# Moving casts, squares and scalings to ScalarE and sums to GpSimd in a two-layer transformer block, with a new order of work

**Profiler page.** How to read it: one execution, slowest core, us unless ns; L and a number is a source line. 1 busy time by engine, 2 the same in 40 slices (tenths; PEclk the granted TensorE clock), 3 DMA queues, 4 the chain that set the end, 5 groups by cost and what they waited for, 6 DMA issues and landing times.

```text
span 1174.9 us, 20203 instructions
## 1 busy us (share of the span) xinstructions
PE 1046.8 (89%) x7224; PEld 532.6 (45%) x7346; DVE 880.1 (75%) x2167; ACT 695.9 (59%) x860; POOL 214.1 (18%) x389
## 2 busy tenths in 40 slices
PE   2489869888999899989999899988999999989997
PEld 1323324433454455434554455433464435546554
DVE  2398987898789877897778877888768874687633
ACT  1247647447864766557665677545756783574644
POOL 7310221202321111220220211220110230110100
PEclk9579979989999999999999999999999999999999
DMA  3470027306070415006060233205042005050000
GB/s 87 88 136 1 10 43 116 68 1 108 2 118 1 84 34 98 21 1 108 11 118 1 46 64 67 61 1 108 1 73 47 1 11 107 1 100 19 2 1 18
DMA packets 215376, 58.15 MB, mean 49 GB/s; under 512 B 203881, under 2 KB 215278, under 8 KB 215278
## 3 DMA queue, kind: packets, MB, share of 16 engines
q1 hardware_dynamic: 215278, 56.85, 26.4%
HBM read 4.40 MB, written 2.10 MB: 6 GB/s over the span
## 4 chain that ended last, share of the span: by engine, by line
PE 67%; DVE 12%; issue 9%; ACT 7%; POOL 1%; DVEq 1%; SPq 1%; POOLq 0%; DMA 0%; another core or an unknown queue 0%; ACTq 0%
PE pv L1071 14%; PE small L1026 12%; PE wide L1053 12%; PE wide L1115 11%; DVE neg_max L859 6%; PE small L1127 4%; PE small L978 3%; ACT probs L699 3%; PE wide L1000 3%; PE small L1029 2%; PE small L1040 2%; PE wide L1056 2%; DVEq L753 1%; ACT q_t L690 1%; PE small L1010 1%
## 5 line engine op out<-in xcount | busy, mean ns | idle before, releaser
L859 DVE TENSOR_REDUCE neg_max<-small 128x1 f32<-128x512 f32 (+3 forms) x1024 | 545.5, 582 | 119.2 <-PE small L1029 64.7
L699 ACT ACTIVATE probs<-wide 128x1024 f32<-128x1024 f32 (+3 forms) x512 | 421.1, 865 | 167.7 <-PE wide L1053 70.9
L1026 PE MATMUL small<-k_t,q_t 128*128 128x512 bf16 (+3 forms) x932 | 291.1, 352 | 41.3 <-DVE neg_max L859 33.7
L1053 PE MATMUL wide<-q_t,k_t 128*128 128x512 bf16 (+3 forms) x994 | 263.6, 342 | 14.1 <-ACT probs L699 8.0
L1071 PE MATMUL pv<-probs,v_one 128*32 128x512 f32 (+3 forms) x2048 | 229.6, 525 | 3.9 <-ACT probs L699 2.6
L1026 PEld LDWEIGHTS small<-k_t,q_t 128*128 128x128 bf16 x1024 | 96.6, 99 | 250.7 <-DVE neg_max L859 97.7
L1053 PEld LDWEIGHTS wide<-q_t,k_t 128*128 128x128 bf16 x1024 | 93.0, 98 | 108.7 <-ACT probs L699 45.9
L618 POOL CAST q_tok<-neg_max 128x16 bf16<-128x16 f32 x64 | 17.6, 276 | 524.9 <-DVE neg_max L859 524.9
L1029 PE MATMUL small<-mask_qk,id_b 128*128 128x128 bf16 x512 | 106.1, 220 | 2.1 <-issue 0.2
L690 ACT ACTIVATE q_t<-small 128x1024 bf16<-128x1024 bf16 x64 | 65.4, 1023 | 66.3 <-PE small L1040 66.2
L1056 PE MATMUL wide<-mask_kq,id_b 128*128 128x128 bf16 x512 | 100.3, 220 | 0.4
(11 more groups left out here) (136 smaller groups left out, 1034.0 us busy)
## 6 DMA issues: line engine op xcount, KB each, us to landing
x<-in_L_attn_z_dram SPq DMA_DIRECT2D x8, 256.0 KB, 2.9
k_t<-k_tok SPq DMA_TRANSPOSE x128, 3.4
out_dram<-x SPq DMA_DIRECT2D x8, 256.0 KB, 2.3
q_t<-q_tok SPq DMA_TRANSPOSE x64, 3.4
room<-in_L_ffn_e_l_dram SPq DMA_DIRECT2D x2, 256.0 KB
room<-in_L_ffn_e_up_dram SPq DMA_DIRECT2D x2, 128.0 KB
room<-in_L_ffn_e_w_dram SPq DMA_DIRECT2D x2, 128.0 KB
room<-in_L_ffn_e_l_dram SPq DMA_DIRECT2D x2, 128.0 KB
```

Source lines behind the costliest of these rows:

```text
L699: nc.scalar.activation(probs[:, step % RING, 2 * half:2 * half + 2, c0:], bank[:, :, c0:], ACT.Exp).then_inc(free, 1)
L859: ins = nc.vector.tensor_reduce(neg_max[:, SET[s, layer], qb, h:h + 1], bank[:, 0:width], AX.X, ALU.max, negate=True)
L1026: ins = nc.tensor.matmul(bank[:, 0:width], q_t[SET[s, layer]][:, h // 2, P * qb:P * (qb + 1)], k_t[SET[s, layer]][:, h % 2, h // 2, 0:widt ...
L1053: ins = nc.tensor.matmul(bank[:, k, c0:], k_t[SET[s, layer]][:, k, pair, P * kb:P * (kb + 1)], q_t[SET[s, layer]][:, pair, c0:], start=Tru ...
```

**Timings so far.**

- Median time (1178.34 to 1179.4): 1178.36 us
- Profiled execution, its own time: 1176.64 us
- Its span in the trace: 1174.9 us
- Mean granted TensorE clock: 0.964
- Busy: TensorE (PE): 1046.8 us, 89%
- Busy: VectorE (DVE): 880.1 us, 75%
- Busy: ScalarE (ACT): 695.9 us, 59%
- Busy: GpSimd (POOL): 214.1 us, 18%

**Computes.**

```python
x = x + attn(layernorm(x))           # z = layernorm(x); returns z + softmax(q k^T / sqrt(8)) v @ w_proj + b
x = x + ffn(layernorm(x))            # ffn on x = layernorm(x):
    h = rms(x) * n1_w
    q, k = rms(heads(h @ wq.T)) * qn_w, rms(heads(h @ wk.T)) * kn_w     # 16 heads of 8 channels
    ao = causal_softmax(q k^T / sqrt(8)) v @ wo.T;  ao[:, :, :32] = 0;  x = x + ao
    xf = rms(x) * n2_w
    probs = softmax(xf @ gate_w.T);  wts = top-2 of probs, renormalised
    o0 = gelu(xf @ e0_up.T) @ e0_down.T
    o1 = silu(xf @ e1_w1.T) * (xf @ e1_w2.T) @ e1_down.T
    o2 = gelu(gelu(gelu(xf @ e2_l1.T) @ e2_l2.T) @ e2_l3.T) @ e2_l4.T
    o3 = gelu(gelu(xf @ e3_down.T) @ e3_up.T) @ e3_out.T
    moe = sum of wts[:, e] * o_e;  moe[:, :, :32] = 0;  return x + moe
```

**Modification.**

- ScalarE makes the sums of squares of the two RMS norms (`Square` with `accum_out`) and applies them; before, VectorE did both with batch statistics.
- ScalarE reads the q, k bank twice: in layer one to the bfloat16 part 1 and to `qk`, in layer two to the squares and to `qk`. It also makes part 1 in layer two and part 2 in both. VectorE keeps the subtraction between them.
- In layer two only k is scaled, by the product of the weights of q and k.
- GpSimd clears the maximum columns and makes the third part of q, behind its work for k.
- The down projection fills both banks of a wide buffer with two token blocks; VectorE multiplies them by the expert weights into a scratch tile (a piece of `h_l2`), and GpSimd adds the four experts and the residual, in three operations.
- `SWITCH`, `AHEAD`, `FEED` and `FIRST` get new values, and `FIRST` has entries by layer or index too.

```diff
-AHEAD = 0.2
-FEED = {"dve": 100.0, "act": 0.0}
+AHEAD = 0.8
+FEED = {"dve": 300.0, "act": 200.0}
-SWITCH = 3.0
-FIRST = {'score': 1, 'route': -202, 'parts_in_rows': 25, 'load': 0, 'expert': -201, ...}
+SWITCH = 12.0
+FIRST = {"apply": -220, "att_t": 154, "down": -13, "expert": -212, "group_out": -25, "head_rms": 123, ...,
+         ("apply", 0): 59, ("apply", 1): -119, ..., ("values", 1): -269}
+        scaled = flat(hid["h_l2"])[:, 0:2 * EXPERTS * OUTC].rearrange("p (k e n) -> p k e n", k=2, e=EXPERTS)

 # gpsimd
+                if name == "down":
+                    k = args[0]
+                    if k == 0:
+                        pool.wait_ge(sum_ready, s + 1)
+                    freed(pool, ("down", s, k))
+                    out2 = x1[s % X1][:, 2 * k:2 * k + 2, KEPT:]
+                    add(scaled[:, :, 0:2, :], scaled[:, :, 0:2, :], scaled[:, :, 2:4, :])
+                    pool.drain()
+                    add(scaled[:, :, 0, :], scaled[:, :, 0, :], scaled[:, :, 1, :])
+                    pool.drain()
+                    add(out2, out2, scaled[:, :, 0, :]).then_inc(down_ready, 1)
...
+                    nc.gpsimd.memset(rows[:, :, :, MAX_ROW:MAX_ROW + 2], 0.0)
+                    nc.gpsimd.tensor_tensor(rows[:, :, :, 4 * HD:5 * HD], <rest of q>, <part2 of q>, ALU.subtract)

 # scalar
+                elif name == "stats":
+                    for k in range(BLOCKS):
+                        ins = nc.scalar.activation(n[w - 2][:, k, :], y[s % 2][:, k, :], ACT.Square, scale=float(D) ** -0.5,
+                                                   accum_out=ms2[w][:, k:k + 1])
+                elif name == "apply":
+                    for k in range(BLOCKS):
+                        ins = nc.scalar.activation(n[w - 2][:, k, :], y[s % 2][:, k, :], ACT.Copy, scale=rstd[w][:, k:k + 1])
...
-                    nc.scalar.activation(qk[:, :, :, :], flat(bank[:, :, :]).rearrange("p (t a n) -> p a t n", a=2, n=D),
-                                         ACT.Copy).then_inc(free, 1)
+                    made = flat(bank[:, :, :]).rearrange("p (t a n) -> p a t n", a=2, n=D)
+                    if layer:
+                        nc.scalar.activation(rest[:, :, :, :], made, ACT.Square)
+                    else:
+                        nc.scalar.activation(part1[:, :, :, :], made, ACT.Copy).then_inc(f1_ready[0], 1)
+                    nc.scalar.activation(qk[:, :, :, :], made, ACT.Copy).then_inc(free, 1)
+                elif name == "part1":
+                    act.wait_ge(q_scaled, s + 1)
+                    nc.scalar.activation(part1[:, :, :, :], qk[:, :, :, :], ACT.Copy).then_inc(f1_ready[1], 1)
+                elif name == "part2":
+                    act.wait_ge(rest_ready[layer], s + 1)
+                    nc.scalar.activation(part2[:, :, :, :], rest[:, :, :, :], ACT.Copy).then_inc(f2_ready[layer], 1)

 # vector
-                        nc.vector.tensor_tensor(sq, qk_all, qk_all, ALU.mult)
-                        settle()
...
-                        nc.vector.tensor_tensor(both, both, qk_w[:, :, :].unsqueeze(2).broadcast_to([P, 2, BLOCKS * HEADS, HD]), ALU.mult)
+                        nc.vector.tensor_tensor(keys, keys, qk_w[:, :].unsqueeze(1).broadcast_to([P, BLOCKS * HEADS, HD]), ALU.mult)
...
-                    nc.vector.tensor_copy(f1, qk_all)
-                    nc.vector.tensor_copy(f2, r).then_inc(parts_ready[layer], 1)
-                    nc.vector.memset(q_tok[SET[s, layer]][:, :, :, MAX_ROW:MAX_ROW + 2], 0.0)
-                    nc.vector.tensor_tensor(q_tok[SET[s, layer]][:, :, :, 4 * HD:5 * HD], <rest of q>, <part2 of q>, ALU.subtract)
...
-                    for e in range(EXPERTS):
-                        ins = nc.vector.scalar_tensor_tensor(
-                            out=x1[s % X1][:, k, KEPT:], in0=bank[:, OUTC * e:OUTC * (e + 1)], scalar=wts[:, k, e:e + 1],
-                            in1=x1[s % X1][:, k, KEPT:], op0=ALU.mult, op1=ALU.add)
+                    nc.vector.tensor_tensor(scaled, bank[:, :, 0:EXPERTS * OUTC].rearrange("p k (e n) -> p k e n", e=EXPERTS),
+                                            wts[:, 2 * k:2 * k + 2, :].unsqueeze(3).broadcast_to([P, 2, EXPERTS, OUTC]), ALU.mult)

 # tensor
-                    for e, (at, source) in enumerate(((E0_DN, "h_e0"), (E1_DN, "h_e1"), (E2_DN, "h_l3"), (E3_DN, "h_e3"))):
-                        ... one small bank, tokens P * k to P * (k + 1), k from 0 to 3
+                    for b in range(2):
+                        tokens = slice(P * (2 * k + b), P * (2 * k + b + 1))
+                        ... one wide buffer, bank b, k from 0 to 1
```

More of the change, by code:

```diff
@@ L109, in tasks @@
                           ("dve", ("project", s, 1)))[w]
-                do("dve", ("stats", s, w), 1.5, source, chain("apply", w))
-                do("pool", ("stats", s, w), 2.2 if w >= 3 else 1.5, ("dve", ("stats", s, w)))
+                if w < 3:
+                    do("dve", ("stats", s, w), 1.5, source, chain("apply", w))
+                else:
+                    do("act", ("stats", s, w), 1.1, source, past("pe", "norm_t", s, w - 2))
+                do("pool", ("stats", s, w), 1.5, ("dve" if w < 3 else "act", ("stats", s, w)))
                 taken = (past("pool", "res1", s), past("pe", "norm_t", s, 0), past("pool", "project", s, 1, back=2),
                          past("pe", "norm_t", s, 1), past("pe", "norm_t", s, 2))[w]
-                do("dve", ("apply", s, w), 1.2, ("pool", ("stats", s, w)), taken,
-                   past("dve", "apply", s, 4, back=2) if w == 2 else None)
+                do("dve" if w < 3 else "act", ("apply", s, w), 1.2 if w < 3 else 1.0, ("pool", ("stats", s, w)), taken,
+                   past("act", "apply", s, 4, back=2) if w == 2 else None)
             do("pool", ("res1", s), 2.6, ("dve", ("apply", s, 1)), chain("stats", 2))
@@ L132, in tasks @@
             do("act", ("route", s, 0), 0.22, ("dve", ("route", s, 0)), table="exp")
-            do("dve", ("route", s, 1), 3.2, ("act", ("route", s, 0)), past("dve", "down", s, BLOCKS - 1))
+            do("dve", ("route", s, 1), 3.2, ("act", ("route", s, 0)), past("dve", "down", s, 1))
             needs = {4: 2, 5: 3, 6: 4}
@@ L140, in tasks @@
                 else:
-                    do("act", task, 0.6 if u == 3 else 1.0, ("pe", task), past("pe", "down", s, BLOCKS - 1), give=task, table="gelu")
-            for k in range(BLOCKS):
+                    do("act", task, 0.6 if u == 3 else 1.0, ("pe", task), past("pe", "down", s, 1), past("pool", "down", s, 1) if u == 4 else None, give=task, table="gelu")
+            for k in range(2):
                 task = ("down", s, k)
[L144 to L148, removed]
+                do("pe", task, 3.7, ("dve", ("expert", s, 1)), *(("act", ("expert", s, u)) for u in (5, 6, 7)),
+                   ("pe", ("down", s, k - 1)) if k else None, ("dve", ("route", s, 1)), ("act", ("expert", s, 6)), take="wide")
+                do("dve", task, 1.0, ("pe", task), ("dve", ("route", s, 1)), ("pool", ("down", s, k - 1)) if k else None, give=task)
+                do("pool", task, 2.4, ("dve", task), ("pool", ("project", s, 1)))
+            do("sp", ("store", s), 0.5, ("pool", ("down", s, 1)))
     def preparation(self, s, layer, past):
@@ L161, in preparation @@
         do("pe", ("qk", s, layer), 1.75, ("act", ("norm_t", s, layer)), prior("dve", "part1"), take="wide")
-        do("act", ("qk", s, layer), 1.0, ("pe", ("qk", s, layer)), prior("dve", "part1"), give=("qk", s, layer))
+        do("act", ("qk", s, layer), 2.0, ("pe", ("qk", s, layer)), prior("dve", "part1"), prior("act", "parts_in_rows"),
+           prior("pool", "parts_in_rows"), give=("qk", s, layer))
         do("pe", ("v", s, layer), 1.0, ("act", ("norm_t", s, layer)), same_set("pe", "values", STEPS - 1), take="small")
@@ L166, in preparation @@
         if layer:
-            for n, cost in enumerate((2.8, 3.4, 2.6)):
-                do("dve", ("head_rms", s, n), cost, ready, prior("pool", "parts_in_rows"), prior("dve", "part2"))
+            for n, cost in enumerate((1.6, 3.4, 2.0)):
+                do("dve", ("head_rms", s, n), cost, ready)
                 ready = ("dve", ("head_rms", s, n))
-        do("dve", ("part1", s, layer), 2.0, ready, prior("act", "parts_in_rows"), prior("pool", "parts_in_rows"), prior("dve", "part2"))
-        do("dve", ("part2", s, layer), 1.6, ("dve", ("part1", s, layer)), same_set("sp", "rows", 1),
+            do("act", ("part1", s, 1), 1.0, ready, prior("pool", "parts_in_rows"))
+            ready = ("act", ("part1", s, 1))
+        do("dve", ("part1", s, layer), 1.3, ready, prior("act", "part2"), prior("pool", "parts_in_rows"))
+        do("act", ("part2", s, layer), 1.0, ("dve", ("part1", s, layer)))
+        do("act", ("parts_in_rows", s, layer), 2.7, ("act", ("part2", s, layer)), same_set("sp", "rows", 1),
            same_set("pe", "max_rows", GROUPS - 1))
```

(115 more changed lines are left out.)

37 lines of the change are left out of this document (16 added, 21 removed).

**Estimate beforehand.** TensorE sets the pace, so only idle time can be won: early idle 20 us, clock 4, later idle 5, less 2 at the end and 5 given back, 22 us net: 1156 us, range 1138 to 1172.

**After the run.** Run time went down by 3.6%.

The changed kernel takes 1136.46 us (1135.75 to 1136.65) against 1178.35 us: a ratio of 0.9644, 95% interval 0.9627 to 0.9661, 42 us less (medians of four runs each). The profiled execution's span fell by 40.0 us, from 1174.9 to 1134.9.

A forecast was written before the change was run, and what follows sets the result against it.

The forecast's parts named there:

- The pace: TensorE, busy 143.54 of 150 us from 300 to 450 us, sets the pace; its matmuls stay, only idle time can be won.
- The early part: TensorE's idle time from 75 to 300 us, 30.7 us: two thirds won, 20 us, plus 4 us from better clock.
- The later part: TensorE's idle time from 300 to 1050 us, about 5%: only 5 us won, as ScalarE is then fuller.
- the sum over idle time: Whole kernel: early idle 20 us, clock 4, later idle 5, less 2 at the end and 5 given back: 22 us net.
- VectorE's relief: Casts, square, third part, scaling, statistics, normalisations and down accumulation leave VectorE: together about 117 of 880 us.
- ScalarE and GpSimd: Work taken over from VectorE: ScalarE gains some 79 us, reaching 66% of the span; GpSimd about 45, from 18%.
- The 5 us set aside for longer chains and held wide banks: 5 us given back for longer chains between engines and for the down projection holding both wide banks.
- The end: After the last multiply, three chained GpSimd adds, up to 1.28 us each for 512 columns, cost 2 us.
- The other side: New ScalarE passes precede exponentials; half the added 79 us shows, early idle gives 25 back: 1192 us; slower 0.11.

**Why the forecast had the sign right and the size too small.**

The main cause: the moved work and an order planned for it, together. VectorE has about 11 us less to do per sequence (98.7 against 109.7 us between two layer-two projections, the tasks that end a sequence's second attention), and in the new order TensorE's weight loads wait less for the other engines: a sequence takes 126 us in place of 135. Neither half does it alone. With the moved work under the old settings the kernel took 1207.65 us, 29 more than before; with new settings but the old division of work 1167.37 and 1178.28 us; with the moved work and settings searched in the same way, none of them the change's, 1144.76 us. The last 8 us are the change's own settings.

Which waits went is in part open. In one sequence, the weight loads waited 6.5 us in place of 8.8 for VectorE's score maxima, but 2.1 in place of 8.8 for ScalarE's exponentials and copies of transposed queries, though ScalarE had 10 us more to do. With the old order kept and VectorE's work merely left out, 70.5 us of it, the waits for maxima fell to 7.2 us, those for ScalarE rose to 9.7, and the sequence got only 1.3 us shorter. So a lighter VectorE is not by itself the gain there; which move or setting took the waits for ScalarE away was not tested alone. It also differs by order: with the moved work and the other new settings it was the maxima that were waited for much less, 60.9 us in the whole run against 97.7.

**The pace.** The forecast said that TensorE sets the pace, that its matmuls stay, and that only its idle time, put at 5% of the later run, can be won. This step failed. The number of matmuls did stay, but their busy time did not: on the mean of three sequences it fell from 127.5 to 122.5 us, more than the idle time (7.1 to 2.9 us), while the weight loads stayed at 65 to 66 us. So part of "busy", in which the ends of matmuls are modelled, could be won too. The waits of the weight loads were the rows to read: 163.1 us for maxima, exponentials and copied queries in the whole run before, 119.2 after. They are no measure of the gain in us, though: with the old division under new settings they fell to 137.5 and 135.5, for a gain of 11 us and of none. The Trainium skill (Perfetto Trace Analysis, Identifying the Most-Contended Engine) says that matmul busy time is no good measure of how close TensorE is to its limit, and names the weight loads' busy share, beside the share of peak arithmetic, in its place. The trace agrees: over the whole run, matmul busy time fell by 24.2 us with the same matmuls, and weight-load busy time stayed (532.6 and 533.7 us, 45% of the span before).

**The early part.** Forecast 20 us of idle time and 4 us from the clock before 300 us; by the first layer-two projection, at 297.6 in place of 310.4 us, 12.8 had come, about half. The clock did recover, from 0.92 to 0.97 between 150 and 300 us, but TensorE's idle time up to that projection fell by only 2.3 us (74.3 to 72.0).

**The later part.** Forecast 5 us, because idle time was small and ScalarE fuller. Idle time from 300 to 1050 us was 45.9 of 750 us, 6%; what came between the first and the last layer-two projection was 31.7 us (819.8 to 788.1), 27.3 of them in three sequences. This term, sized from matmul idle time, is the one that missed. The early part gave 11 us less than forecast and this one 27 more, so by luck the two errors cancelled in part: 12.8 and 31.7 us, less 4.5 at the end, make the 40.0 of the span. The time ended 1.5 us below the range.

**What was at hand.** The planner's own lengths for the two kernels, 1140.8 and 1086.6 us, could be had from their code before any run. Their difference, 54 us, is nearer to the 42 us measured than the 22 that the sum over idle time gave.

**VectorE's relief.** Forecast 117 of 880 us; measured 91.8. The listed operations left as reckoned (the multiplies at 957 ns against an estimated 930), but the score maxima took 7.6 us more and one normalisation 6.3 us more. Most of the rest is overlap of neighbouring instructions, which busy time counts once: the groups of VectorE add up to 928.1 us before and 825.6 after, 102.5 less. How much VectorE's time is worth differed by order and amount: 70.5 us taken off it with the old order kept gave 18 us, and 158 us put back on it with the changed order kept cost 158 us (the granted clock fell too, from 0.974 to 0.927).

**ScalarE and GpSimd.** Forecast 79 us more on ScalarE, measured 74.8; the forecast names 32 passes, but the passes it lists are 40, and its 79 needs these. GpSimd: forecast 45, measured 36.9. The 5 us set aside for longer chains and held wide banks do not show in the waits for exponentials, 39.7 us against 45.9 before.

**The end.** Forecast 2 us for the chained sums on GpSimd. From the start of the last weight load of the down projection to the end it was 4.6 us before and 6.7 after: right. The whole stretch behind the last layer-two projection grew by 4.5 us.

**The other side.** The forecast named new ScalarE passes ahead of exponentials in a fixed order, 1192 us. This is close to what the moved work does under the old settings: 1207.65 us, with weight loads waiting 69.3 us for exponentials (45.9 before) and 111.9 for maxima (97.7). The waits for exponentials did grow as named, by 23.4 us; those for maxima, which this rival did not name, grew by 14.2. The settings decide whether this shows.

**What to carry to other kernels.**

Where engines run fixed orders, look for a stall where it is taken: in the waits of weight loads, per repeated unit of work and by the engine waited for, and not in matmul idle time alone. Here, work taken off an engine was worth little until the order was planned for it (18 us of 70.5), and moved work under the old settings lost 29 us; so judge a move and its order together, and treat the old division with the same effort before the gain is put down to either. Where a planner is part of the kernel, read its own length first.

**What the runs showed of the hardware.**

A VectorE normalisation can stand still while GpSimd works. Of the 128x128 scalings of z to n, the median stayed at 340 to 346 ns, but their mean rose from 339 ns (longest 347) to 544 ns (longest 1314) in the changed kernel. One such place in the changed kernel, first VectorE's rows, then GpSimd's:

```profile
273.28 2.08 DVE L867 TENSOR_SCALAR n<-z,mv,rstd 128x128 f32<-128x128 f32 x4
275.29 0.25 DVE L928 RECIPROCAL rec<-small 128x16 f32<-128x16 f32 x1
```

```profile
273.44 0.21 POOL L650 MEMSET q_tok<- 128x128 bf16 x1
273.61 1.16 POOL L651 TENSOR_TENSOR q_tok<-rest,part 128x512 bf16<-128x512 f32 x1
```

Four scalings that take 340 ns each elsewhere need 2.08 us here. One of them lasts from 273.54 to 274.85 us, until 0.08 us after GpSimd's operation ends at 274.77. The Trainium skill (SBUF — State Buffer, "SBUF: two separate sides") has a lock that would do this: VectorE, in its faster two-port modes, and GpSimd share a pair of ports, and the one that starts first holds it for its whole instruction. The trace fits that, but no run tests it alone. By the group's totals it cost 6.3 us of VectorE time, while the scalings of x to y, slowed before already, took 1.7 us less (20.6 to 18.9). Where work falls in time matters, not only who does it: GpSimd has the third part of q in the kernel with the moves under the old settings too, and there the mean is 381 ns; with the old division under the second new settings, where VectorE keeps that part, it is 451.

A square with a running sum on ScalarE is two instructions: each of the 64 squares took 304 ns, and reading the sum out 194 ns. The second is nearly hidden behind the next square: the two groups are busy 18.9 and 12.4 us, but both together, by the windows of this line alone (last row: stretch, length, ScalarE's busy us), only 20.33.

```profile
L707 ACT ACTIVATE n<-y 128x128 f32<-128x128 f32 x64 | 18.9, 304 | 6.9 <-DVE y L867 6.5 <-DVE y L945 0.4
L707 ACT ACTIVATION_READ_ACCUMULATOR n<-y 128x1 f32 x64 | 12.4, 194 | 0.0
```

```profile
0.00:1134.90 1134.90, 20.33 (x128) 0.97 0.28 51
```
